# Another order of the call lists of four engines in an RWKV layer kernel

## What was changed

The calls in the lists of TensorE, VectorE, ScalarE and GpSimd stand in another order. SyncE's list, the operations, their waits and their buffers are as they were. The diff is 19,000 characters long; these are its parts around the places that are spoken of below.

```diff
 # GpSimd
             root_1(3)
+            halo_root(0)
             difference(1)
+            wck_to_low(0)
+            root_1(4)
+            log_ratio(0)
             wcv_to_low(0)
             wcv_to_low(1)
             wcv_to_low(2)
+            wck_to_low(1)
             wcv_to_low(3)
-            root_1(4)
-            halo_root(0)
-            log_ratio(0)
-            wck_to_low(0)
-            wck_to_low(1)
+            log_ratio(1)
             root_1(5)
-            log_ratio(1)
...
 # ScalarE
             logs_and_exps()
+            mixed_key()
+            evac_xa(1)
             mixed_value()
-            evac_xa(1)
-            mixed_key()
+            evac_xa(2)
+            fall_0(0)
             wck_to_high(0)
+            rise_0(0)
+            exp_fall_0(0)
+            exp_rise_0(0)
+            evac_xa(3)
+            log_sum(0)
             wck_to_high(1)
-            wck_to_high(2)
-            wck_to_high(3)
-            mixed_receptance()
-            evac_xa(2)
             wcv_to_high(0)
             wcv_to_high(1)
+            rise(0)
+            fall(0)
+            exp_rise(0)
             wcv_to_high(2)
+            fall_0(1)
+            rise_0(1)
             wcv_to_high(3)
-            fall_0(0)
-            rise_0(0)
...
 # VectorE
             stats_1(0)
+            first_consts()
             moments_1(0)
+            identity_b()
             variances_1(0)
             norm_1(0)
-            first_consts()
             evac_first()
...
             rhs_rounded(0)
+            running_max(0)
+            log_ratio_0(0)
+            norm_1(3)
+            key_in(1)
             rhs_rounded(1)
...
             scan_aa(4)
             halo_norm_2()
             value_step(0)
-            scan_s(5)
+            quant_scale(2)
             weighted_step(0)
             halo_affine()
             whole_step(0)
+            seam_xb()
+            gated(0)
+            quant_evac(1)
+            scan_s(5)
+            quant_inverse(2)
+            residual(0)
...
             key_mix(0)
-            quant_scale(3)
+            scan_s(6)
+            xck_to_low(0)
             whole_step(1)
-            quant_inverse(3)
-            xck_to_low(0)
-            scan_s(6)
             gated(1)
...
             square_low(0, 1)
-            quant_scaled(2)
-            log_ratio_0(7)
-            weigh(6)
+            largest(3)
...
 # TensorE
             turn_1(0)
+            value(0)
+            set_up()
             turn_1(1)
-            set_up()
             key(0)
             turn_1(2)
-            value(0)
+            turn_1(3)
             key(1)
...
+            receptance(3)
             hidden(1, 3)
-            receptance(3)
-            receptance_c(2)
             value_c(1, 0)
             value_c(1, 1)
+            receptance_c(2)
+            hidden(2, 0)
             turn_2(3)
```

More of the change, by code:

```diff
@@ L341, in _ @@
             wcv_to_low(2)
+            wck_to_low(1)
             wcv_to_low(3)
-            root_1(4)
-            halo_root(0)
-            log_ratio(0)
-            wck_to_low(0)
-            wck_to_low(1)
+            log_ratio(1)
             root_1(5)
-            log_ratio(1)
+            root_1(6)
+            wck_to_low(2)
+            root_1(7)
             log_ratio(2)
-            root_1(6)
-            root_1(7)
-            wck_to_low(2)
+            log_ratio(3)
             wck_to_low(3)
-            log_ratio(3)
             log_ratio(4)
             difference(6)
-            add_x(0)
             halo_root(1)
@@ L361, in _ @@
             difference(7)
+            add_x(0)
             root_2(0)
@@ L364, in _ @@
             log_ratio(6)
+            add_x1(0)
             add_x(1)
@@ L367, in _ @@
             difference_b(1)
-            add_x1(0)
             log_ratio(7)
-            add_x(2)
+            add_x1(1)
             root_2(2)
@@ L373, in _ @@
             root_2(3)
-            add_x1(1)
+            add_x(2)
             add_x1(2)
@@ L553, in _ @@
             logs_and_exps()
+            mixed_key()
+            evac_xa(1)
             mixed_value()
-            evac_xa(1)
-            mixed_key()
+            evac_xa(2)
+            fall_0(0)
             wck_to_high(0)
+            rise_0(0)
[3 more added lines that the diff above has]
+            log_sum(0)
             wck_to_high(1)
-            wck_to_high(2)
-            wck_to_high(3)
-            mixed_receptance()
-            evac_xa(2)
             wcv_to_high(0)
             wcv_to_high(1)
+            rise(0)
+            fall(0)
+            exp_rise(0)
             wcv_to_high(2)
+            fall_0(1)
+            rise_0(1)
             wcv_to_high(3)
-            fall_0(0)
-            rise_0(0)
[L569 to L573, removed]
-            outer_norm(0)
[L575 to L582, removed]
+            exp_fall(0)
+            exp_rise_0(1)
+            exp_fall_0(1)
+            mixed_receptance()
+            outer_norm(0)
+            log_sum(1)
             fall_0(2)
-            log_sum(1)
             rise_0(2)
@@ L587, in _ @@
             exp_rise_0(2)
+            evac_xa(4)
+            fall(1)
             rise(1)
-            fall(1)
+            wck_to_high(2)
             exp_rise(1)
@@ L592, in _ @@
             log_sum(2)
+            outer_norm(1)
             rise_0(3)
             fall_0(3)
-            outer_norm(1)
             exp_rise_0(3)
@@ L598, in _ @@
             rise(2)
-            quant(0)
+            fall(2)
             exp_rise(2)
-            fall(2)
             log_sum(3)
             exp_fall(2)
+            quant(0)
+            evac_xa(5)
             quant_whole(0)
-            outer_norm(2)
-            evac_xa(5)
+            rise(3)
+            exp_rise(3)
+            fall(3)
+            halo_exps()
+            exp_fall(3)
             rise_0(4)
[L608 to L611, removed]
+            fall_0(4)
             exp_rise_0(4)
-            fall_0(4)
-            halo_exps()
             exp_fall_0(4)
             evac_xa(6)
+            wck_to_high(3)
+            quant(1)
             log_sum(4)
-            quant(1)
             quant_whole(1)
+            outer_norm(2)
             rise(4)
@@ L622, in _ @@
             exp_rise(4)
-            outer_norm(3)
+            exp_fall(4)
+            exps_and_tanhs()
+            gate_u(0)
+            rise_0(5)
             fall_0(5)
-            exp_fall(4)
-            rise_0(5)
+            gate_r(0)
+            exp_rise_0(5)
             exp_fall_0(5)
[L628 to L631, removed]
             logs_and_exps()
             log_sum(5)
+            evac_xa(7)
             rise(5)
+            quant(2)
             exp_rise(5)
             fall(5)
-            evac_xa(7)
-            quant(2)
             exp_fall(5)
@@ L642, in _ @@
             evac_xb(0)
+            gate_r(1)
             fall_0(6)
+            rise_0(6)
+            exp_rise_0(6)
+            exp_fall_0(6)
             quant_whole(2)
[L645 to L648, removed]
             xck_to_high(0)
+            outer_norm(3)
             gate_c(0)
@@ L653, in _ @@
             relu(0, 0)
-            quant(3)
             square_high(0, 0)
+            square(0, 0)
             rise(6)
             relu(0, 1)
-            square(0, 0)
+            fall(6)
             square(0, 1)
@@ L661, in _ @@
             relu(0, 2)
-            square_high(0, 1)
-            evac_xb(1)
+            exp_fall(6)
             exps_and_tanhs()
             gate_u(2)
[L666 to L670, removed]
+            evac_xb(1)
+            square_high(0, 1)
             square_high(0, 2)
@@ L673, in _ @@
             square(0, 2)
+            fall_0(7)
+            gate_r(2)
             exp_fall_0(7)
-            gate_r(2)
+            rise_0(7)
+            xck_to_high(1)
             exp_rise_0(7)
-            square_high(0, 3)
+            quant(3)
+            gate_c(1)
             quant_whole(3)
-            gate_c(1)
             logs_and_exps()
             log_sum(7)
+            relu(1, 0)
+            square_high(0, 3)
+            square_high(1, 0)
             square(0, 3)
-            relu(1, 0)
             relu(1, 1)
+            rise(7)
+            square(1, 0)
+            exp_rise(7)
             fall(7)
-            rise(7)
-            exp_rise(7)
             exp_fall(7)
-            square_high(1, 0)
-            evac_xb(2)
-            square(1, 0)
             square(1, 1)
             square_high(1, 1)
+            evac_xb(2)
             exps_and_tanhs()
+            gate_r(3)
             gate_u(3)
             relu(1, 2)
-            gate_c(2)
+            relu(1, 3)
             xck_to_high(2)
-            gate_r(3)
-            relu(1, 3)
+            square_high(1, 2)
+            square_high(1, 3)
             square(1, 2)
             square(1, 3)
-            square_high(1, 2)
-            square_high(1, 3)
+            gate_c(2)
             relu(2, 0)
```

(221 more changed lines are left out.)

## What the kernel has to compute

```python
def _L0_attn_ref(x, ...):
    xa = _ln(x, ln1_g, ln1_b)
    xp = _shift(xa)
    xk = xa * rk + xp * (1.0 - rk)        # xv and xr likewise
    k = jnp.einsum('btc,dc->btd', xk, Wk)  # v and r likewise
    wkv = _wkv(w, u, k, v)                # a scan over time with exp and log
    x1 = x + jax.nn.sigmoid(r) * wkv
    xb = _ln(x1, ln2_g, ln2_b)
    xpb = _shift(xb)
    xck = xb * crk + xpb * (1.0 - crk)    # xcr likewise
    kc = jnp.square(jax.nn.relu(jnp.einsum('btc,dc->btd', xck, Wck)))
    vc = jnp.einsum('bth,dh->btd', kc, Wcv)
    return x1 + jax.nn.sigmoid(jnp.einsum('btc,dc->btd', xcr, Wcr)) * vc
def _L0_ffn_ref(lhs, rhs):                # int8 rows of lhs, int8 columns of rhs
    ...
    return acc.astype(jnp.float32) * lhs_scale * rhs_scale
xn = _layernorm(x, axis=-1)
x = x + _L0_attn_ref(xn, ...) + _L0_ffn_ref(xn, L0_ffn_rhs)
```

## The kernel as it stood

| | before |
|---|---|
| time, median of 3 runs | 154.91 us (154.88 to 155.11) |
| span of the profiled execution, slowest core | 152.5 us |
| spans of the 8 cores | 149.8 to 152.5 us |
| TensorE matmul busy | 131.3 us (86%) |
| VectorE busy | 132.7 us (87%) |
| ScalarE busy | 114.2 us (75%) |
| GpSimd busy | 55.0 us (36%) |
| chain that ended last | VectorE 34%, TensorE 24%, issue 10%, DMA 9%, ScalarE 9%, GpSimd 6% |

### Profiler output for the unedited kernel

The page is one execution under the profiler, slowest core; times in us unless marked ns, Lnnn a source line. Parts: engine busy times, 40 slices in busy tenths (PEclk is TensorE's granted clock), DMA queues, the critical chain, the costliest instruction groups (busy, mean ns, idle before and its releaser), DMA issues.

```text
span 152.5 us, 2545 instructions; the slowest of 8 cores (149.8 to 152.5 us)
## 1 busy us (share of the span) xinstructions
PE 131.3 (86%) x808; PEld 116.3 (76%) x808; DVE 132.7 (87%) x309; ACT 114.2 (75%) x211; POOL 55.0 (36%) x57
## 2 busy tenths in 40 slices
PE   6807969774599999997798999999999999999990
PEld 6706759562489888866576789979997999999990
DVE  2579999999999999999999999999899999860733
ACT  3036667639999988999589799999969937826740
POOL 2141405994227910940352043500821069400000
PEclk9975899989779998999999999999999999999999
DMA  3798891000000000000000000000000200100202
GB/s 81 216 267 284 259 306 41 0 0 0 2 0 0 0 0 6 0 0 0 0 0 0 4 0 2 0 2 4 2 0 0 73 0 0 42 31 0 69 2 69
DMA packets 6223, 6.72 MB, mean 44 GB/s; under 512 B 577, under 2 KB 5954, under 8 KB 6210
## 3 DMA queue, kind: packets, MB, share of 16 engines
q1 hardware_dynamic: 6210, 6.57, 14.2%
HBM read 5.52 MB, written 1.05 MB: 43 GB/s over the span
## 4 chain that ended last, share of the span: by engine, by line
DVE 34%; PE 24%; issue 10%; DMA 9%; ACT 9%; POOL 6%; SPq 5%; DVEq 0%; ACTq 0%
PE bank L1550 11%; PE bank L1529 9%; DMA xn_all<-in_wcv 9%; SPq L217 5%; DVE ss L897 3%; DVE aa L912 3%; POOL wcv_l L279 3%; PE bank L1512 2%; DVE mx L878 2%; DVE base_all L827 2%; DVE e L904 2%; DVE xcr L1085 2%; DVE st L1060 1%; POOL h_rsq L294 1%; DVE kc_l L1106 1%
## 5 line engine op out<-in xcount | busy, mean ns | idle before, releaser
L320 POOL TENSOR_TENSOR dd<-dd,ls 128x512 f32<-128x512 f32 x8 | 10.4, 1306 | 34.0 <-ACT ls L454 33.9
L1550 PE MATMUL bank<-wcv_h,kc_h 128*128 128x256 f32 x64 | 18.7, 292 | 0.1
L1550 PE MATMUL bank<-wcv_l,kc_h 128*128 128x256 f32 x64 | 17.9, 280 | 0.0
L1550 PE MATMUL bank<-wcv_h,kc_l 128*128 128x256 f32 x64 | 17.9, 280 | 0.0
L1106 DVE TENSOR_TENSOR kc_l<-kc,kc_h 128x512 fp32r<-128x512 f32 x16 | 12.4, 786 | 5.9 <-ACT kc L551 5.4
L1376 PE MATMUL bank<-ident,nrm 128*128 128x128 f32 x48 | 8.1, 294 | 7.2 <-DVE nrm L796 6.9
L1529 PE MATMUL bank<-xck_h,wck_h 128*128 128x256 f32 x64 | 13.5, 292 | 0.4 <-DVE xck_l L1099 0.4
L538 ACT ACTIVATE hid<-bank 128x512 f32<-128x512 f32 x16 | 9.1, 589 | 5.3 <-PE bank L1529 5.3
L1396 PE MATMUL bank<-xa,wk_now 128*128 128x256 f32 x32 | 9.5, 424 | 3.7 <-ACT xa L429 3.7
L1529 PE MATMUL bank<-xck_l,wck_h 128*128 128x256 f32 x64 | 12.6, 278 | 0.0
L1529 PE MATMUL bank<-xck_h,wck_l 128*128 128x256 f32 x64 | 12.6, 278 | 0.0
(11 more groups left out here) (156 smaller groups left out, 397.1 us busy)
## 6 DMA issues: line engine op xcount, KB each, us to landing
x_all<-in_x SPq DMA_DIRECT2D x3, 512.0 KB, 11.5
base_all<-in_wck SPq DMA_DIRECT2D x1, 1024.0 KB, 10.3
xn_all<-in_wcv SPq DMA_DIRECT2D x1, 1024.0 KB, 14.1
out<-base_all SPq DMA_DIRECT2D x3, 256.0 KB, 2.5
x_all<-in_x SPq DMA_DIRECT2D x2, 128.0 KB, 2.1
wk_s<-in_wk SPq DMA_DIRECT2D x1, 256.0 KB, 3.8
wv_s<-in_wv SPq DMA_DIRECT2D x1, 256.0 KB, 4.7
x_all<-in_x SPq DMA_DIRECT2D x1, 256.0 KB, 5.6
```

Of the source, the lines that this page charges most:

```text
L320: pool.tensor_tensor(dd[t % RING][:], dd[t % RING][:], ls[:], ALU.subtract).then_inc(dd_ok, 1)
L1550: ins = pe.matmul(place[:, s, :], kk[:, k, s * P:(s + 1) * P], w[:, 2 * j + k, :], start=(j == 0 and k == 0 and i == 0 and (s == 0 or apart)),
```

## Expected

VectorE was taken to pace the kernel until the products of hidden and value_c flood TensorE, which then sets the end. The terms +1.0 - 1.5 - 0.3 - 0.5 gave about -1.3 us: 153.6 us, expected 150.8 to 156.2 us.

## Timing with the edit

New time over old: 1.035, so slower.

With the new order the kernel took 160.11 us (159.32 to 160.77, 6 executions). The kernel before had 154.88 to 155.11 us in the three executions that set its time. The ratio is 1.035, 95% interval 1.030 to 1.040: slower. In every execution of the changed kernel at least two cores ran with a lower TensorE clock, so its times are those of that state, while the kernel before took 161.35 to 163.12 us in three more of its six executions, which its time and the ratio leave out.

A forecast was written before the change was run, and what follows sets the result against it.

The forecast's parts named there:

- The start: First tile: first_consts, now ahead of moments_1(0), waits for the columns; 1.5 us of delay, about 1 us stays.
- The ramp: Scan chain starts some 5 us earlier and GpSimd's wcv_to_low work is spread; 1.5 us gained from blocking and idle time.
- The path to hidden: largest(3) moved saves 0.66 us before value_step(0); scan_s(6), about 1.39 us, precedes xck_to_low(0), whole_step(1) leaves; net gain 0.3 us.
- The last stage: Late on TensorE, value_c(1, 0) and value_c(1, 1) ahead of receptance_c(2) fill small gaps; gain 0.5 us or less.
- The strongest other way: Both engines full: delayed start carried to the end, GpSimd blocks VectorE as often as before; 156.0 us; chance of slower 0.36.

## Looking back

### Why the prediction was wrong

The prediction was 153.6 us, a little faster, and the kernel became slower: 160.11 us against 154.91 us. The main cause is TensorE's clock. In all 18 executions of the changed kernel two to eight cores ran at a lower clock. In the three that were profiled it fell from 1.00 to 0.81 between 32 and 63 us and did not come back to 1.00. On such a core the same matmuls took 1.22 times as long, and it ended at 156.4 us or later; all other cores of the 18 executions ended by 148.7 us.

On the two chips where both kernels stood side by side in later executions, at least one core fell in 1 of 13 and 1 of 17 executions of the kernel before, and in 4 of 4 and 8 of 8 of the changed one. On the chip of the result it was six of six for the changed kernel and, to judge by their times, three of six for the kernel before; these three, 161.35 to 163.12 us, are slower than every execution of the changed kernel (159.32 to 160.77 us). The same holds on the two other chips (162.76 against 161.68 us at most, 164.68 against 163.05 us). So with a fall in both the new order isn't the slower one: it loses by falling more often.

With Wk, Wv and Wr zeroed, and everything else kept, the changed kernel didn't fall in any of 6 executions and took 149.54 us. So the loss is the clock, and the fall needs the operands of the fp32 projections of key, value and receptance, or what is computed from their results. On one chip the changed kernel took 161.53 us with its data and 149.36 us with zeros for x and all weight matrices: the fall costs 12.2 us.

**The missed step.** The prediction summed durations as if TensorE kept its clock: "time moves only if an engine idles less, blocks less, or reaches the work that feeds the last stage sooner". That left out that an order can change the speed of the work itself. A sign stood in the trace of before: on cores 4 and 5 the granted clock was 0.81 from 29.5 to 33 us and from 58.5 to 62 us, and came back to 1.00 each time. The prediction made nothing of it. Windows of core 4 of the kernel before: the window, its length, then busy us and instructions of TensorE's matmuls, its weight loads, VectorE, ScalarE and GpSimd, then the granted clock, DMA share and GB/s:

```profile
56.00:58.00 2.00, 2.00 (x12) 1.65 (x11) 2.00 (x7) 2.00 (x5) 0.00 (x0) 1.00 0.00 0
60.00:62.00 2.00, 2.00 (x9) 1.72 (x8) 1.97 (x11) 1.48 (x4) 0.81 (x1) 0.81 0.01 4
62.00:64.00 2.00, 2.00 (x12) 1.66 (x11) 2.00 (x5) 2.00 (x4) 2.00 (x3) 1.00 0.00 0
```

**The start.** A delay of 1.5 us for the first tile was foreseen, because first_consts waits for the columns ahead of moments_1(0), with 1 us staying. The term was too large. On the profiled core VectorE waited 0.56 us for the columns, and the first norm began 2.63 us behind the statistics of the second half of x, against 1.82 us on the same core before: a delay of 0.8 us. On core 0, with zeroed data in both orders, that half landed later, the wait lay in its shadow, and the first norm began at 6.70 us against 6.68 us. That core still ended 3.4 us earlier than before.

**The ramp.** An earlier start of the scan chain by some 5 us was foreseen, worth 1.5 us by less blocking and idling of VectorE, and 0.66 us for moving largest(3). At equal clocks the chain began 6.3 us earlier (23.0 against 29.3 us), and the first value_step 2.8 us (64.2 against 67.0 us). With the 1 us of the start taken off, the terms made a lead of 1.2 us there, and it measured 2.8 us: right in kind and too small. VectorE's busy time fell from 131.0 to 124.5 us for the same instructions:

```profile
25.00:65.00 40.00, 36.36 (x177) 30.81 (x178) 39.74 (x103) 36.23 (x72) 22.58 (x20) 0.96 0.01 1
```

```profile
25.00:65.00 40.00, 37.13 (x186) 31.65 (x185) 39.08 (x105) 38.20 (x77) 20.78 (x17) 0.95 0.00 1
```

These are windows of core 0 in the zeroed kernels, before and changed, with the columns as above. In the new order VectorE (the third pair of numbers) runs two more instructions in these 40 us and is busy 0.66 us less. Over the whole span the 16 kc_l subtractions took 11.0 us instead of 12.4 us, and four pw writes of 128x2 values 0.6 us instead of 1.7 us. Much of that lies outside the ramp: before, the two longest kc_l subtractions took 1.78 and 1.19 us at 125 to 128 us, where GpSimd ran its additions to the output, and in the changed kernel none took more than 0.81 us. In the ramp the instruction that stood beside wcv_to_low before is a pw write that took 1.26 us at 23.30 us and 0.15 us in the changed order. The long first scan_s that the prediction read (two instructions in 2.44 us on core 4, the longer one beside wcv_to_low) was no trait of the kernel: in the profiled execution before, the longest scan_s took 1.80 us on core 4 and 1.70 us on core 7, and 0.80 us or less on the other six. The long instructions stand beside GpSimd work, but that this work is what blocked VectorE is only argued, as no run took it away.

**The path to hidden.** scan_s(6) ahead of xck_to_low(0) and whole_step(1) behind it were nearly to cancel the gain of 0.66 us from largest(3); the sum kept 0.3 us of it, so about 0.4 us was to be lost. The lead shrank from 2.8 to 2.4 us there (81.7 against 84.1 us), as the sum had it, though no run moved these calls alone.

**The last stage.** At most 0.5 us was foreseen for TensorE's gaps. The lead grew by 1.0 us, from 2.4 us to 3.4 us, by the end of the core (146.4 against 149.8 us); which calls brought it was not tested. In all the reordering was worth 4.3 us of device time at equal clocks (149.36 against 153.64 us with zeroed data), where 1.3 us was forecast, and the clock took back more than that.

**The strongest other way** named a delayed start and unchanged blocking, with 156.0 us. The kernel did end on that side, by neither of them.

**What stays open** is which property of the new order brings the fall. An unbroken load of TensorE isn't enough: the kernel before with 12 matmuls in its gaps ran it for 26.96 of 27 us from 38 to 65 us at a clock of 1.00, and fell in 1 of 12 executions, as seldom as without them. Whether gaps at the right place would prevent the fall is open. With three pauses put into TensorE's list, the first behind 48 us, the changed kernel still fell in 8 of 8 executions, but on that chip it fell at 33 us, ahead of every pause; and the first filled gap, at 35.2 us, stood behind that moment too. The traces hold a hint. In the changed order, with or without the pauses, TensorE's clock drops to 0.5, the 1.2 GHz level, between 21 and 28 us on most cores and comes back as the first long wave of projections begins. Counted over the five profiled executions of that order with real data, taken in pairs of neighbouring cores (0 and 1, 2 and 3, and so on): of 12 pairs in which both cores showed this dip 7 fell, of 8 pairs in which at most one did none fell. The dip alone isn't enough, since with Wk, Wv and Wr zeroed all eight cores had it and none fell. Nor is it needed: in the order of before, with the gaps filled, cores 6 and 7 fell at 30 to 31 us with the clock at 1.00 from 18 us on, and cores 4 and 5 of the kernel before had their short fall at 29.5 us after 1.00 since 16.5 us. No experiment moved the dip, so this is a correlation within the new order.

### What to carry to other kernels

When a reordering makes a kernel slower, read the granted clock of every core before looking for a wait: two groups of cores in one execution, 147 and 158 us here, say that the order of the work isn't what differs between them. Run both kernels once with zeroed data, if their times don't otherwise depend on it; that separates the worth of the schedule (4.3 us here) from the price of the clock. Before an edit is taken as a test of what sets off an event, see in the trace that it acts ahead of the event: here the first pause stood behind 48 us and the clock fell at 33 us. And compare chips with care: the kernel before fell in 1 of 17 executions on one chip and in 4 of 7 on another, so a variant means something only beside the kernel before and the changed one on its own chip.

### What the runs showed of the hardware

- The granted clock has a stretch at 0.81 beside 1.00 and 0.5. It came and went within four microseconds in the kernel before, with TensorE busy for 4.00 of 4 us from 58 to 62 us, and stayed in the changed one: from 62.5 to 156 us on one core, and on another, on another chip, from 33 us to its end at 160 us, but for 3.4 us at 0.5.
- It came in pairs of neighbouring cores (0 and 1, 2 and 3, 4 and 5, 6 and 7): in each of the 104 executions whose clocks were recorded both cores of a pair ran at a mean clock of 0.87 or less or neither did. In the first profile of the changed kernel only cores 6 and 7 fell, while 4 and 5, of the same die, kept 1.00 with the same load. The Trainium skill, "TensorE: Matmul & The Clock Gate", in the part on the clock gate, speaks of the whole die and of a third core on it starting dense matmuls; the measurement differs here, as one pair fell alone. With Wk, Wv and Wr zeroed all eight cores kept 1.00 through the hidden and value_c stage, where TensorE was busy for 59.23 of 60 us on core 4.
- It depends on the operands: with zeros for x and all weight matrices 0 of 14 executions had it, over both orders. The same part of the Trainium skill says that zeros don't trip the limiter, and these runs agree.
- Zeros in Wk, Wv and Wr alone were enough to keep it away (0 of 6 executions, against 8 of 8 with all the data on the same chip).
